# Small products of a cross-attention kernel moved from VectorE to GpSimd

## The edit

The row factors, the scaling of 1/z, the semantic products and the image weights are computed by GpSimd; the row factor is the guarded square sum times its inverse root in place of a reciprocal; the mask carries the power of two that the weights' product used to apply. New semaphores hand the results over. For the last tile VectorE still scales 1/z.

```diff
--- before.py
+++ after.py
@@ -251,6 +251,7 @@
         z_link, z_ready, text_ready, nsq_ready, ninv_ready, chain = (
             sem(n) for n in ("z_link", "z_ready", "text_ready", "nsq_ready", "ninv_ready", "chain"))
         ip_kept_ready, ip_ready = sem("ip_kept_ready"), sem("ip_ready")
+        zinv_ready, sem_ready, ipsum_ready = sem("zinv_ready"), sem("sem_ready"), sem("ipsum_ready")
         diff_ready, eip_ready, ipw_ready, pip_ready, pip_zero = (
             sem(n) for n in ("diff_ready", "eip_ready", "ipw_ready", "pip_ready", "pip_zero"))
         text_hi, text_lo, pip_hi, pip_lo, oT_go, ld_text, ld_pip, ld_wv, y_psum, res_ready = (
@@ -559,6 +560,7 @@
             across(4, N_WO)
             across(5, N_WKI)
             across(6, N_WVI)
+            pool.wait_ge(fac_ready, 6)
             prepared(pool)
             nc.gpsimd.memset(o_hl[:, PIP:], 0.0).then_inc(pip_zero, 1)
 
@@ -569,8 +571,37 @@
                 nc.gpsimd.tensor_tensor(n_inv[:, heads], n_sq[:, heads], minus_half[:, heads], ALU.pow
                                         ).then_inc(ninv_ready, 1)
 
+            def row_factors(n, u):
+
+                pool.wait_ge(e_ready, (n - 1) * NG)
+                pool.wait_ge(xrn_ready, n + 1)
+                nc.gpsimd.tensor_tensor(row_n[:, u:u + 1], x_sqg[:, u:u + 1], x_rn[:, u:u + 1], ALU.mult
+                                        ).then_inc(rown_ready, 1)
+                pool.wait_ge(rown_ready, n + 1)
+                nc.gpsimd.tensor_tensor(row_c[:, u:u + 1], row_n[:, u:u + 1], F(C1), ALU.mult).then_inc(rowc_ready, 1)
+                nc.gpsimd.tensor_tensor(row_ip[:, u:u + 1], row_n[:, u:u + 1], F(C2), ALU.mult).then_inc(rowc_ready, 1)
+
+            def semantic(n, u):
+
+                pool.wait_ge(ninv_ready, 2 * n + 2)
+                nc.gpsimd.tensor_tensor(sem_raw, stats[:, u, :, W_A:W_Z],
+                                        repeated(n_inv.rearrange("p (h a) -> p h a", a=1), 2, NIP), ALU.mult
+                                        ).then_inc(sem_ready, 1)
+
+            def image_weights(n, col):
+
+                pool.wait_ge(ipsum_ready, n + 1)
+                nc.gpsimd.tensor_tensor(ip_w, ip_inv, repeated(mask_sb[:, col], 1, HEADS), ALU.mult
+                                        ).then_inc(ipw_ready, 1)
+                pool.wait_ge(ipw_ready, n + 1)
+                nc.gpsimd.tensor_tensor(p_ip.rearrange("p (h n) -> p h n", n=NIP), e_ip,
+                                        repeated(ip_w.rearrange("p (h a) -> p h a", a=1), 2, NIP), ALU.mult
+                                        ).then_inc(pip_ready, 1)
+
             def text_part(n, u):
 
+                pool.wait_ge(zinv_ready, n + 1)
+                nc.gpsimd.tensor_tensor(z_rho, z_inv, repeated(F(RHO), 1, HEADS), ALU.mult).then_inc(z_ready, 1)
                 pool.wait_ge(z_ready, n + 1)
                 if not before(n, 1):
                     pool.wait_ge(text_lo, n)
@@ -603,11 +634,12 @@
                 nc.gpsimd.tensor_tensor(parts[:, :, LO], e[:, g, :, 0:32].rearrange("p (a h) t -> p a h t", a=2),
                                         parts[:, :, HI], ALU.subtract).then_inc(rest_lo, 1)
 
-            for n, u, _b, _f in tiles(pool):
+            for n, u, b, _f in tiles(pool):
                 for g in range(NG):
                     last_tile = known(n) and n + 1 >= NT
                     rest_low(n * NG + g, (u * NG + g) % 2, g)
                     if g == 0 and not before(n, 2):
+                        image_weights(n - 2, bass.ds((n - 2) % TPB if known(n) else n - 2 - b * TPB, 1))
                         residual(n - 2, u)
                     if g == 1 and not before(n, 2):
                         pip_low(n - 2)
@@ -620,14 +652,22 @@
                     if g == 2 and last_tile:
                         norm_inverse(n - 1, 0)
                         norm_inverse(n - 1, 1)
+                        semantic(n - 1, 1 - u)
+                    if g == 4 and loads_ahead(n):
+                        row_factors(n + 2, u)
                     if g in (3, 4) and not before(n, 1) and not last_tile:
                         norm_inverse(n - 1, g - 3)
+                    if g == 4 and not before(n, 1) and not last_tile:
+                        semantic(n - 1, 1 - u)
                     if g == 4 and not before(n, 1):
                         text_low(n - 1)
+            image_weights(NT - 2, slice(TPB - 2, TPB - 1))
             residual(NT - 2, 0)
             pip_low(NT - 2)
             norm_inverse(NT - 1, 0)
             norm_inverse(NT - 1, 1)
+            semantic(NT - 1, 1)
+            image_weights(NT - 1, slice(TPB - 1, TPB))
             pip_low(NT - 1)
             residual(NT - 1, 1)
 
@@ -648,7 +688,7 @@
             if kind == "ctxT":
                 return plain(ctxT[:, a, :], bank[:, 0:C_ALL])
             if kind == "mask":
-                return plain(mask_sb[:], bank[:, 0:TPB])
+                return plain(mask_sb[:], bank[:, 0:TPB], P_UP)
             if kind == "kT":
                 src = bank[:, 0:B * C_IPN].rearrange("p (b w) -> p b w", b=B)
                 both(lambda hl: k_nat[:, hl, :, a, 0:TR], src[:, :, C_REST:C_REST + TR], KF)
@@ -1077,9 +1117,9 @@
                         accum_out=ege[:, u, g * HG + j:g * HG + j + 1])
                 last.then_inc(dots, 1)
 
-            CH = 6
-
-            def tail_a(n, u):
+            CH = 4
+
+            def tail_a(n, u, end=False):
 
                 z = stats[:, u, :, W_Z]
                 dve.wait_ge(stats_ready, (n + 1) * NG)
@@ -1089,46 +1129,34 @@
                 nc.vector.tensor_tensor(z_sq, z, z, ALU.mult).then_inc(chain, 1)
 
                 nc.vector.tensor_copy(ip_kept, ip_score[:, u]).then_inc(ip_kept_ready, 1)
-                nc.vector.reciprocal(z_inv, z).then_inc(z_link, 1)
+                nc.vector.reciprocal(z_inv, z).then_inc(zinv_ready, 1)
                 dve.wait_ge(chain, n * CH + 1)
                 dve.wait_ge(dots, (n + 1) * NG)
                 nc.vector.scalar_tensor_tensor(out=n_sq, in0=z_sq, scalar=F(GSC), in1=ege[:, u, :],
                                                op0=ALU.mult, op1=ALU.max).then_inc(nsq_ready, 1)
-                dve.wait_ge(z_link, n + 1)
-                ts(z_rho, z_inv, F(RHO)).then_inc(z_ready, 1)
+                if end:
+                    dve.wait_ge(zinv_ready, n + 1)
+                    ts(z_rho, z_inv, F(RHO)).then_inc(z_ready, 1)
 
             def tail_b(n, u):
 
-                dve.wait_ge(ninv_ready, 2 * n + 2)
-                nc.vector.tensor_tensor(sem_raw, stats[:, u, :, W_A:W_Z],
-                                        repeated(n_inv.rearrange("p (h a) -> p h a", a=1), 2, NIP), ALU.mult
-                                        ).then_inc(chain, 1)
-                dve.wait_ge(chain, n * CH + 2)
+                dve.wait_ge(sem_ready, n + 1)
                 dve.wait_ge(ip_kept_ready, n + 1)
                 nc.vector.scalar_tensor_tensor(out=fused, in0=sem_raw, scalar=SEM_SCALE * 2.0 ** -7,
                                                in1=ip_kept, op0=ALU.mult, op1=ALU.add
                                                ).then_inc(chain, 1)
+                dve.wait_ge(chain, n * CH + 2)
+                nc.vector.tensor_reduce(f_max, fused, axis=AX_X, op=ALU.max).then_inc(chain, 1)
                 dve.wait_ge(chain, n * CH + 3)
-                nc.vector.tensor_reduce(f_max, fused, axis=AX_X, op=ALU.max).then_inc(chain, 1)
-                dve.wait_ge(chain, n * CH + 4)
                 nc.vector.tensor_tensor(f_diff, fused, repeated(f_max.rearrange("p (h a) -> p h a", a=1), 2, NIP),
                                         ALU.subtract).then_inc(diff_ready, 1)
 
-            def tail_c(n, col):
+            def tail_c(n):
 
                 dve.wait_ge(eip_ready, n + 1)
                 nc.vector.reduce_sum(ip_sum, e_ip, AX_X).then_inc(chain, 1)
-                dve.wait_ge(chain, n * CH + 5)
-                nc.vector.reciprocal(ip_inv, ip_sum).then_inc(chain, 1)
-                dve.wait_ge(chain, n * CH + 6)
-                ts(ip_w, ip_inv, mask_sb[:, col], P_UP).then_inc(ipw_ready, 1)
-                dve.wait_ge(ipw_ready, n + 1)
-                if not before(n, 1):
-                    dve.wait_ge(pip_lo, n)
-                nc.vector.tensor_tensor(
-                    p_ip.rearrange("p (h n) -> p h n", n=NIP), e_ip,
-                    repeated(ip_w.rearrange("p (h a) -> p h a", a=1), 2, NIP), ALU.mult
-                ).then_inc(pip_ready, 1)
+                dve.wait_ge(chain, n * CH + 4)
+                nc.vector.reciprocal(ip_inv, ip_sum).then_inc(ipsum_ready, 1)
 
             def add_residual(n, u, half, bank=BANK_M):
 
@@ -1166,14 +1194,11 @@
                         tail_a(n - 1, 1 - u)
                     if g == 4 and not before(n, 1):
                         tail_b(n - 1, 1 - u)
-                    if g == 4 and loads_ahead(n):
-                        row_factors(n + 2, u)
```

(7 more changed lines are left out.)

## The program it belongs to

```python
q = heads(hidden_states @ W_q)                       # 2 x 20 heads x 2048 x 32
k_t, v_t = heads(text_ehs @ W_k), heads(text_ehs @ W_v)
probs_t = softmax(einsum('bhsd,bhtd->bhst', q, k_t) * attn_scale)      # 150 text tokens
text_out = einsum('bhst,bhtd->bhsd', probs_t, v_t)
k_ip, v_ip = heads(ip_ehs @ W_k_ip), heads(ip_ehs @ W_v_ip)           # 4 image tokens
attn_scores = einsum('bhsd,bhnd->bhsn', q, k_ip) * attn_scale
qsem = l2norm(einsum('bhst,bte->bhse', probs_t, text_ehs))
sem = einsum('bhse,bne->bhsn', qsem, l2norm(ip_ehs))
probs_ip = softmax(attn_scores + 0.5 * sem) * spatial_mask[None, None, :, None]
ip_out = einsum('bhsn,bhnd->bhsd', probs_ip, v_ip)
out = (text_out + ip_out) @ W_out + b_out + residual
```

## The kernel as it stood

| What | Value |
|---|---|
| time, median of 3 runs | 787.68 us (786.75 to 790.2) |
| the profiled execution's own time | 791.43 us |
| its span | 789.6 us, granted TensorE clock 0.983 |
| TensorE busy | 703.4 us (89%) |
| VectorE busy | 652.8 us (83%) |
| ScalarE busy | 586.6 us (74%) |
| GpSimd busy | 447.0 us (57%) |
| chain that ended last | PE 44%, DVE 21%, ACT 12%, issue 11%, DMA 6%, POOL 3% |
| one tile, 320.7 to 341.4 us | PE 19.44, DVE 18.20, ACT 17.27, POOL 13.86 us busy of 20.7 |
| GpSimd, one 128x80 operation (L590) | 335 ns |
| GpSimd, one inverse norm (L569) | 1955 ns |
| TensorE idle before the scores at 448.15 us (L1321) | 0.28 us, ended by ACT L817 |

### Profiler output for the unedited kernel

One profiled execution on the slowest core, in us unless ns is written; L12 is line 12 of the kernel. 1 busy time (PEld: TensorE's weight loads), 2 busy tenths in 40 slices (PEclk: granted clock), 3 DMA queues, 4 the chain that ended last, 5 costly groups with the idle time before them and its releaser, 6 DMA issues.

```text
span 789.6 us, 24522 instructions
## 1 busy us (share of the span) xinstructions
PE 703.4 (89%) x7780; PEld 592.2 (75%) x7780; DVE 652.8 (83%) x2524; ACT 586.6 (74%) x1659; POOL 447.0 (57%) x504
## 2 busy tenths in 40 slices
PE   5999757888999999999999999999999999999877
PEld 3667546777888878787888888888888888878754
DVE  5478867888888888888898888888888888888884
ACT  2136388777888888888888888888888888888861
POOL 3210023666667676666666666666666666676453
PEclk9999978999999999999999999999999999999998
DMA  8676334556655665656666576655665655655432
GB/s 317 234 197 182 69 92 118 121 136 150 151 136 140 149 149 140 149 137 136 150 153 148 145 152 155 149 141 138 151 149 149 149 134 143 152 143 131 116 62 80
DMA packets 186482, 114.38 MB, mean 145 GB/s; under 512 B 147432, under 2 KB 164088, under 8 KB 186432
## 3 DMA queue, kind: packets, MB, share of 16 engines
q1 hardware_dynamic: 186432, 113.76, 58.2%
HBM read 57.38 MB, written 20.97 MB: 99 GB/s over the span
## 4 chain that ended last, share of the span: by engine, by line
PE 44%; DVE 21%; ACT 12%; issue 11%; DMA 6%; POOL 3%; SPq 2%; DVEq 1%; POOLq 0%; ACTq 0%
PE ps L1333 12%; PE ps L1361 11%; DVE area L1074 6%; ACT area L706 5%; ACT area L817 5%; PE ps L1379 5%; PE ps L1321 4%; PE ps L1286 3%; DMA area<-area 3%; PE ps L1309 3%; DVE area L1054 3%; PE ps L1346 2%; DMA xT<-x_hl 2%; PE ps L1370 2%; DVE area L887 2%
## 5 line engine op out<-in xcount | busy, mean ns | idle before, releaser
L817 ACT ACTIVATE area<-ps,area,row_c 128x150 f32<-128x150 f32 x640 | 256.2, 487 | 1.3
L706 ACT ACTIVATE area<-ps 128x512 f16<-128x512 f32 (+4 forms) x401 | 172.7, 431 | 95.9 <-PE ps L1309 36.8
L1361 PE MATMUL ps<-t_main,area 128*128 128x187 f16 x1920 | 187.0, 247 | 13.4 <-ACT area L706 12.0
L603 POOL TENSOR_TENSOR area<-area 128x128 f16<-128x128 f32 x160 | 67.9, 425 | 205.5 <-ACT area L706 205.4
L1361 PEld LDWEIGHTS ps<-t_main,area 128*128 128x128 f16 x1920 | 160.0, 98 | 30.7 <-issue 25.6
L1074 DVE CUSTOM_DVE_ANT_0 area<-ps,area 128x150 f32<-128x150 f32 x640 | 161.1, 308 | 13.1 <-PE ps L1370 12.7
L1333 PE MATMUL ps<-wo_hl,area 128*128 128x320 f16 x930 | 148.1, 302 | 6.1 <-DMA area<-area 4.9
L1309 PE MATMUL ps<-xT,wq_hl 128*128 128x128 f16 x2400 | 146.0, 221 | 7.3 <-DMA xT<-x_hl 7.3
L1054 DVE TENSOR_REDUCE area<-ps 128x4 f32<-128x600 f32 x160 | 124.5, 778 | 31.8 <-PE ps L1321 26.0
L1309 PEld LDWEIGHTS ps<-xT,wq_hl 128*128 128x128 f16 x2400 | 139.4, 98 | 8.7 <-issue 5.1
L1065 DVE TENSOR_TENSOR area<-ps,area 128x512 f16<-128x512 f32 x160 | 109.9, 687 | 35.9 <-ACT area L706 35.0
(11 more groups left out here) (119 smaller groups left out, 828.4 us busy)
## 6 DMA issues: line engine op xcount, KB each, us to landing
area<-q_back SPq DMA_DIRECT2D x128, 160.0 KB, 3.2
x_in<-in_x SPq DMA_DIRECT2D x32, 320.0 KB, 3.2
q_back<-area SPq DMA_DIRECT2D x32, 320.0 KB, 2.2
area<-in_x SPq DMA_DIRECT2D x32, 320.0 KB, 3.0
out<-area SPq DMA_DIRECT2D x31, 320.0 KB, 2.3
area<-area SPq DMA_TRANSPOSE x222, 2.3
area<-in_L_xattn_W_k SPq DMA_DIRECT2D x2, 1280.0 KB, 10.8
area<-in_L_xattn_W_v SPq DMA_DIRECT2D x1, 2560.0 KB, 17.9
```

What stands on the lines that cost most here:

```text
L706: return nc.scalar.activation(o, i, ACT.Copy, scale=scale)
L817: last = nc.scalar.activation(e[:, g, j, :], src, ACT.Exp, bias=s_bias[:, par, j // 2, j % 2:j % 2 + 1], scale=row_c[:, u:u + 1])
L1361: nc.tensor.matmul(ps[:, BANK_N + pr, hh * W:(hh + 1) * W], eT[:, par, e_part, j * P:(j + 1) * P], t_main[:, t_part, b, g * HG + j, :], st ...
```

## Expected

Between tiles TensorE and VectorE were taken as nearly full. Per tile, +0.9 us wait for the text less 0.65 us regained gives +0.25; over some 29 tiles +7, less absorption +5: 793 us, range 776 to 803.

## Timing with the edit

Change in run time: -1.1%.

The changed kernel takes 779.75 us in the median of 6 runs (778.86 to 783.74), against 788.59 us of before in the same sessions: the ratio is 0.989, interval 0.987 to 0.992. It is faster by 1.1%, 13 us under the time that was predicted.

A forecast was written before the change was run, and what follows sets the result against it.

The forecast's parts named there:

- TensorE waits up to 0.9 us: Product of the text: its transpose would land near 443.7 to 444.0, costing TensorE up to 0.9 us per tile.
- a slack of 0.4 us: Before the change, the text's transpose lands at about 442.6, 0.4 us before TensorE needs it.
- the slow side: Whole kernel: slower by over 0.5%, chance 0.43; the forecast was +5 us.
- The gain term: Tile boundary: TensorE gets back only its idle time for ScalarE's exponentials, about 0.65 us per tile.
- its premise: Tile boundary: with work taken off VectorE, maxima start about 1.2 us earlier.
- a saving: VectorE's image tail: the mask product's 0.79 us plus its link leaves VectorE.
- The way to the fast side: Text transposes land in 3.5 us, wait under 0.4, 0.3 to 0.5 back per tile: 775 us; faster by over 0.5%: 0.33.

## Review

### Why the prediction was wrong

The prediction was 793 us, slower by 0.7%; the kernel took 779.75 us, faster by 1.1% (ratio 0.989, interval 0.987 to 0.992).

Instants are counted from the start of the 60 products of the queries, with which TensorE's work at the boundary of two tiles begins. The image tail is what VectorE does in `tail_b` and `tail_c`; behind it, in VectorE's fixed order, stand the maxima of the scores of the next tile's group 1.

**The main cause of the gain: the mask product and the last image product left VectorE ahead of these maxima.** A tile gets longer or shorter as they start later or earlier. They started at 4.49 us before and at 4.06 us after the change; a tile went from 20.76 to 20.36 us. With these two products alone moved to GpSimd the kernel took 771.4 us (ratio 0.978), with maxima at 3.82 us. With all of the change but them it took 810.4 us (1.027), with maxima at 5.14 us. The two do not add up to the change, since with the two products alone moved the tail is ready at 3.3 us, 0.5 us before the scores are, and that half microsecond can pay for something: 3.3 us is 1.2 earlier than before, the rest of the change makes it 0.65 later, together that is about 0.5 earlier, and 0.43 was measured. VectorE's total work is not the measure: the rest of the change takes work off VectorE and costs 21 us.

**The step that failed: "TensorE waits up to 0.9 us" for the transposed text.** The prediction was right that GpSimd's added operations in group 4 put off the text's low part by 1 us (0.96 measured, from 1.54 to 2.50 us). It set that against a slack of 0.4 us, from a median landing of 4.0 us, and entered 0.9 us per tile. TensorE's idle time right ahead of the product of the text, whatever ended it, was 3.9 us in the 25 tiles between 200 and 740 us before and 4.8 us after: 0.03 us per tile more. What the profile puts down to the transposes there went from 2.7 to 5.8 us for the products and from 2.0 to 6.2 us for the weight loads; even both together are 0.28 us per tile. The transposes had more slack than 0.4 us (in most tiles they landed at 5.4 to 6.0 us and TensorE began the product at 6.18 or 6.39), and the later ones landed 3.5 us after their issue, at 6.23 to 6.28, just as TensorE got there. Most of what is left falls on a few tiles between 390 and 520 us, in which they land late in the kernel before too. So the term was at least three times too large, and it alone carried the forecast to the slow side.

**The gain term was also too large, for its premise failed.** The prediction said that maxima 1.2 us earlier can return TensorE's idle time for exponentials, 0.65 us per tile; the maxima came 0.43 us earlier and a tile gained 0.40. Between 540 and 705 us TensorE's idle time ahead of the scores fell from 0.89 to 0.57 us per tile. In the two fastest kernels (the two products alone moved, and the change with its row factors one group later) the maxima wait for their scores and no longer for VectorE. There that idle time fell to 0.48 and 0.47, and a tile gained 0.65 and 0.68 us. That this meets the 0.65 us of the prediction is in part luck, for only 0.4 of it is idle time ahead of the scores.

**What the prediction missed: the price was paid on VectorE.** It had the maxima 1.2 us earlier; they were 0.43 us earlier. GpSimd's added operations push its long subtraction (1.41 us) right onto the first operation of VectorE's image tail, which reads two operands in SBUF, and that operation lasts until GpSimd's is done: 1.27 us in the mean, where the same arithmetic took 0.24. With the row factors moved out of GpSimd's way by one group, the operation took 0.67 us in the median in place of 1.24, the maxima started at 3.82 us, and the kernel took 772.3 us. With GpSimd's extra work alone, VectorE's first product of the tail rose from 0.27 to 1.23 us in the median, the maxima started at 5.53 us, and the kernel took 818.1 us. The sign was in the profile of before: the mask product (20 elements per partition) took 0.79 us beside the addition of the residual, and ended 0.03 us after it. The prediction read it as a saving, and did not ask onto what the moved work would fall. The Trainium skill, "GPSIMD Engine Reference", section 1 on the specifications, says that GpSimd's SBUF interfaces are shared with VectorE, with contention for its instructions in a two-port mode or with two SBUF inputs. The traces agree for the products with two SBUF inputs, which end 0.1 us after GpSimd's subtraction. The mask product has one tensor input and is held up too; in which mode it ran, no trace here shows.

**The range** (776 to 803 us) held the time, but the forecast was on the wrong side. The way to the fast side that it named, transposes that land in 3.5 us, a short wait, and 0.3 to 0.5 us per tile back, with 775 us, is close to what happened. It is right for the text; that the 0.40 us fell into it is in part luck, since the prediction knew nothing of the image score that GpSimd's subtraction holds up.

**What stays open.** Why the transposes land sooner when issued 1 us later. Why VectorE idles 0.26 us ahead of the maxima in every second tile of the change. And the length of the few tiles between 390 and 540 us in which transposes land late, which differs from kernel to kernel and was not traced.

### What to carry to other kernels

When small operations move between VectorE and GpSimd, price the instant and not the sum: find which VectorE instruction the next stage stands behind, and see which operations with two SBUF operands will now coincide with a long GpSimd instruction. In this kernel each of those cost the rest of that instruction, and so did one scaling with a single tensor operand. Split a mixed move into its parts before judging it: here one part was worth 17 us and the other cost 21, and the fastest kernels were the one part alone (771.4 us) and the whole with three tiny operations placed one group later (772.3 us).

### What the runs showed of the hardware

- A VectorE operation on 128x80 float32 with both operands in SBUF takes 0.24 us, and 1.24 us in the median (1.32 at most) when GpSimd has begun a 1.41 us subtraction 0.2 to 0.3 us ahead of it; when the subtraction had begun 0.8 us ahead, the operation took 0.67 us. In the changed kernel it ended 0.10 us after the subtraction in each of 27 tiles. The scaling of 128x20 by the mask, with one tensor operand in SBUF, took 0.55 to 0.79 us (0.62 in the mean) beside a 1.55 us addition, and ended 0.03 us after it. Beside the same addition a reduction within SBUF (0.23), a reciprocal (0.28), an operation with one operand in PSUM and one in SBUF (0.68) and a scaling of 128x6 within SBUF (0.22) kept their times.
- The same DMA transpose of the text, issued about 0.95 us later in the tile, was issued in 1.33 us and not 1.68, and landed in 3.5 us and not 3.8 (medians, 200 to 740 us). It did so in both kernels with the delay: 3.4 us with GpSimd's extra work alone. The cause was not isolated.
